# Spacing indirect gathers by a memset on GpSimd, and ranking the last tiles sooner, in a fused attention and mixture-of-experts kernel

**Profiler page.** The page is one execution under the profiler, slowest core; times in us unless marked ns, Lnnn a source line. Parts: engine busy times, 40 slices in busy tenths (PEclk is TensorE's granted clock), DMA queues, the critical chain, the costliest instruction groups (busy, mean ns, idle before and its releaser), DMA issues.

```text
span 220.7 us, 5210 instructions
## 1 busy us (share of the span) xinstructions
PE 207.9 (94%) x1684; PEld 168.7 (76%) x1684; DVE 144.6 (66%) x467; ACT 111.4 (50%) x350; POOL 106.3 (48%) x145
## 2 busy tenths in 40 slices
PE   7789999999999879959999999999999999999993
PEld 2457767776556338759899989999999999999982
DVE  6267445458478968834676776666666666668895
ACT  2425545344452936725555555555655556544431
POOL 7301222321252477177566565657676650777620
PEclk9999999999999999988999999999999999999999
DMA  5599999999311145677888998998875762233222
GB/s 147 158 308 277 287 300 261 245 245 240 82 58 25 59 108 142 215 214 204 240 275 260 242 283 254 256 271 265 250 206 144 186 174 75 74 95 85 85 48 95
DMA packets 37725, 41.03 MB, mean 186 GB/s; under 512 B 3874, under 2 KB 35044, under 8 KB 37700
## 3 DMA queue, kind: packets, MB, share of 16 engines
q1 hardware_dynamic: 32932, 27.21, 44.4%
q0 software_dynamic: 4048, 12.98, 22.8%
q10 hardware_dynamic: 720, 0.52, 0.8%
HBM read 32.97 MB, written 7.74 MB: 184 GB/s over the span
## 4 chain that ended last, share of the span: by engine, by line
PE 77%; DVE 8%; DMA 6%; issue 4%; ACT 2%; POOL 2%; ACTq 0%; DVEq 0%; POOLq 0%
PE bank L757 15%; PE scores L773 11%; PE scores L746 9%; PE bank L746 9%; PE scores L736 6%; PE bank L541 5%; PE bank L556 4%; PE scores L522 3%; PE bank L779 3%; DMA gate_w<-in_ctx_dram 3%; PE bank L485 2%; PE bank L504 2%; PE scores L517 2%; DMA gate_w<-xn_dram,slot_token 2%; DMA xe<-xn_dram,slot_token 2%
## 5 line engine op out<-in xcount | busy, mean ns | idle before, releaser
L465 POOL DMA_INDIRECT gate_w<-xn_dram,slot_token x56 | 58.5, 1045 | 35.0 <-PE bank L746 11.1
L962 ACT ACTIVATE gate_w<-scores,gate_w 128x256 f32<-128x256 f32 x56 | 26.5, 473 | 41.3 <-PE scores L773 41.3
L757 PE MATMUL bank<-y_high,scatter 128*128 128x256 f32 x156 | 45.1, 317 | 0.8 <-DVE y_low L1270 0.8
L757 PE MATMUL bank<-y_low,scatter 128*128 128x256 f32 x156 | 39.9, 283 | 0.0
L773 PE MATMUL scores<-down_all,work 96*128 96x256 f32 x128 | 38.7, 384 | 0.0
L428 POOL TENSOR_SCALAR_AFFINE_SELECT gate_w<-gate_w 128x256 f32<-128x256 f32 x32 | 12.2, 406 | 44.7 <-ACT gate_w L870 44.7
L757 PEld LDWEIGHTS bank<-y_high,scatter 128*128 128x128 f32 x156 | 29.8, 191 | 3.2 <-issue 1.2
L1265 DVE TENSOR_SCALAR scatter<-tokens,slot_token 128x256 fp32r<-128x256 f32 (+1 forms) x64 | 24.6, 385 | 10.4 <-PE bank L757 9.4
L757 PEld LDWEIGHTS bank<-y_low,scatter 128*128 128x128 f32 x156 | 30.0, 192 | 0.1
L1268 DVE CAST y_high<-gate_w 128x256 fp32r<-128x256 f32 x56 | 18.2, 325 | 17.7 <-ACT gate_w L962 17.2
L946 ACT COPY work<-scores 128x256 f32<-128x256 f32 x64 | 23.3, 365 | 7.0 <-PE scores L736 6.9
(11 more groups left out here) (191 smaller groups left out, 326.9 us busy)
## 6 DMA issues: line engine op xcount, KB each, us to landing
gate_w<-_L_ffn_gate_up_proj_dram SPq DMA_DIRECT2D x8, 768.0 KB, 10.9
down_all<-in_L_ffn_down_proj_dram SPq DMA_DIRECT2D x16, 384.0 KB, 9.8
gate_w<-_L_ffn_gate_up_proj_dram SPq DMA_DIRECT2D x32, 192.0 KB, 4.1
ye_dram<-gate_w SPq DMA_DIRECT2D x42, 128.0 KB
gate_w<-xn_dram,slot_token POOLq DMA_INDIRECT x56, 4.2
ye_dram<-xe SPq DMA_DIRECT2D x5, 128.0 KB
x_sb<-in_x_dram SPq DMA_DIRECT2D x2, 256.0 KB, 4.9
ye_dram<-xn SPq DMA_DIRECT2D x3, 128.0 KB
```

The source lines that it names most:

```text
L465: pool.indirect_dma_start(out=rows, out_offset=None, in_=xn2_dram, in_offset=bass.IndirectOffsetOnAxis(ap=slot_token[:, e:e + 1], axis=0), ...
L757: last = nc.tensor.matmul(bank[6 + t // 2][:, t % 2 * H:t % 2 * H + H], scatter[e % 2][:, t * P:t * P + P], (y_high, y_low)[part][e % 2][: ...
L962: nc.scalar.activation(y_of(e), y_bank(e)[:, 0:H], ACT.Copy, scale=weight_of(e)).then_inc(y_done, 1)
```

**Old kernel.**

| what | value |
| --- | --- |
| time before, median of 3 runs | 223.75 us (223.03 to 223.81) |
| the profiled execution's own time | 222.41 us |
| its span, first to last instruction | 220.7 us |
| TensorE matmuls busy | 207.9 us, 94% |
| VectorE busy | 144.6 us, 66% |
| ScalarE busy | 111.4 us, 50% |
| GpSimd busy | 106.3 us, 48% |
| mean granted TensorE clock | 0.991 |

**Task.**

```python
x = x + tanh(g_xattn[0]) * attention(layernorm(x), ctx, Wq, Wkv, Wout)     # 2 x 256 tokens, H = 256
h = layernorm(x).reshape(-1, H)
topw, topi = top_k(softmax(h @ router_weight.T), 8)
topw = topw / topw.sum(-1)
pos = place of each (token, choice) among the tokens of its expert, in token order
xe = zeros((64, 128, H)).at[topi.flat, pos].set(repeat(h, 8), mode='drop')  # at most 128 tokens an expert
g, u = split(einsum('ech,ehf->ecf', xe, gate_up), 2)                        # 2 x 96 columns
ye = einsum('eci,eih->ech', silu(g) * u, down)
x = x + tanh(g_ffn[0]) * sum over choices of topw * ye[expert, pos]
```

**Change tried.** Single searches go from nine to seven, so the ranked search also gives columns 7 and 8. The marking of ranks and places of batch 1 and the two matmul groups that use them move to earlier steps. The wait of gathers for TensorE's progress is cut to the one that the reuse of memory needs; instead GpSimd fills 384 unused columns with zeros before each gather but the first and waits until that is done. Scatters of the first 24 experts come at an earlier step.

```diff
-SINGLES = 9
+SINGLES = 7
-LEAD = 5
-GAIN = 6
+PAUSE = 384
...
+        pause = take(PAUSE)
...
         def spread_in(e):
-            return e + max(2, 6 - e // 6)
+            return e + max(2, 4 - e // 4)
...
                 if e >= XE_SEMS:
                     pool.wait_ge(xe_in[e % XE_SEMS], 16 * (e // XE_SEMS))
-                if e >= SINGLES:
-                    pool.wait_ge(gu_mm, max(free_after, e - LEAD - (e - SINGLES) // GAIN))
+                if free_after:
+                    pool.wait_ge(gu_mm, free_after)
+                if e:
+                    pool.memset(pause, 0.0).then_inc(paused, 1)
+                    pool.wait_ge(paused, e)
                 pool.indirect_dma_start(
...
-                if s in (5, 6):
-                    find_ranked(s - 3)
+                if s in (2, 3):
+                    find_ranked(s)
...
             mark_slots(FIRST_FOUND)
+            mark_experts(1, 0)
             for s in range(E + 3):
...
-                if s == 2:
-                    mark_experts(1, 0)
+                if s == 0:
+                    mark_experts(1, 1)
+                elif s == 1:
+                    mark_places(2)
+                elif s == 2:
+                    mark_places(3)
                 elif s == 3:
-                    mark_experts(1, 1)
-                elif s == 4:
-                    mark_places(2)
-                elif s == 5:
-                    mark_places(3)
-                elif s == 6:
                     read_ranked()
```

More of the change, by code:

```diff
@@ L252, in flamingo_moe @@
             sem(n) for n in ("places_known", "distances", "ranked_act", "ranked_done", "ranked_mm", "all_slots"))
+        paused = sem("paused")
         xe_in = [sem(f"xe_in{i}") for i in range(XE_SEMS)]
```

**Predicted.** Where the change acts, TensorE was taken as bound by the token gathers. Scatters 1.0, expert 10 sooner 0.9 and clock 1.5, less 0.5 of small waits, made about 2.9 us less: 220.8 us, range 218.8 to 224.3.

**Effect.** The kernel now needs 2.8% more time.

The changed kernel takes 229.44 us (median; 226.67 to 232.24) against 222.52 us for the kernel before in the same comparisons: a ratio of 1.028, 95% interval 1.0221 to 1.034, so it is slower. (The ratio leaves out executions that were in a slower state, among them the profiled one, so it is not just the quotient of the medians; the third experiment's profile, which was not in that state, shows the same pitch of gathers.) The profiled execution took 230.32 us, with a span of 228.6 us.

A forecast was written before the change was run, and what follows sets the result against it.

The forecast's parts named there:

- The stall of 2.56 us near 96 us: TensorE's idle time before expert 9's rows; to be spread over experts 2 to 9 in pieces under 0.5 us.
- the clock loss: Granted clock of only 0.67 over the 4 us after that stall; 1.3 to 1.7 us should be saved.
- The earlier scatters: On TensorE, about two more scatters run in the spread waits and are done when expert 10 is turned: 1.0 us.
- A gather with its memset takes 1.8 us: On GpSimd: memset about 0.43 us, gather 1.0 to 1.07, issue 0.3; pitch 1.8 us where 1.31 was possible.
- Later scatters and the tail only shift: Work behind the first experts, to the kernel's end: it only moves in time, with no term in the sum.
- The way to a slower kernel: Pitch 2.05 us on GpSimd, gather 50 landing near 182.5 us, not 177; about 228 us; chance of slower 0.16.

The follow-up runs named there:

- third experiment: The changed kernel with VectorE's additions of gathered rows two steps later and nothing else moved; 230.29 us, ratio 1.0347 to the kernel before.

**Why the prediction was wrong.**

**The main cause, as measured.** The change turned GpSimd from an engine with slack into the one that sets the end. It now needs 1.94 us for each token gather (1.23 gather, 0.44 memset, 0.27 semaphore), so the last of the 64 starts at 198.33 us instead of 179.34. The sixteen gathers of result rows stand behind them in GpSimd's program, and so the last of those starts at 220.31 us instead of 209.93; the final additions on VectorE wait for it. With the old pacing put back alone (a wait for TensorE's progress ahead of each gather, no memset), the kernel took 220.29 us (0.9898 of before) instead of 229.44 (1.028). With the memset narrowed to 32 columns (144 ns) it took 221.91 us in one run.

**The forecast: 220.8 us, range 218.8 to 224.3. Measured: 229.44 us.** Its steps:

- *The stall of 2.56 us near 96 us would be spread over experts 2 to 9, expert 10 turned 0.9 us sooner and the clock loss saved: 2.9 us less.* This gain failed by itself, apart from the loss. In the changed kernel the ranked slots come 3.0 us sooner, but experts 7 and 8 now wait for them too: TensorE waits 2.33 us for expert 7, and expert 10 is turned at 100.51 us against 98.61. With the subtraction cut short, which brought the pitch to 1.74 us, the waits for rows did come in eight pieces of at most 0.7 us, and the clock from 96 to 100 us was 1.00 instead of 0.67; still expert 10 was turned at 100.18 us, expert 30 only 0.7 us sooner than before, and the time was 0.9984 of before. The earlier scatters pay a little later on: with the old pacing, expert 30 is turned 1.6 us sooner than before.
- *A gather with its memset takes 1.8 us.* This is the term that was mis-sized. The memset was right (0.44 us for 0.43), the semaphore too (0.27 for 0.3), but the gather is 1.23 us and not 1.0 to 1.07. The estimate took the gather's length from rows in which it had fallen into gaps of VectorE's work, though the same trace has gathers of 1.12 to 1.25 us where they start under VectorE's subtraction. The 0.14 us between 1.8 and 1.94 makes 63 x 0.14 = 8.8 us by the last token gather.
- *Later scatters and the tail only shift.* This step failed. It put at nothing what a later end of the token gathers does to the work behind them on GpSimd. The row gathers are in the same program, and the kernel before shows their slack: 6.97 us of idle time ahead of the first. The token gathers ended 19.0 us later against a slack of 7. (The forecast's own pitch of 1.8 us already puts the last token gather near 189.9 us, 10.6 us later and past that slack; with the pitch measured at 1.74 us, in the run with the short subtraction, the last row gather started at 209.24 us and the tail did not suffer.)
- *The way to a slower kernel was a pitch of 2.05 us, with TensorE waiting for the rows of gather 50, 228 us.* The time was nearly right, by luck, since the place was not (and the trace before has expert 50 turned at 178.03 us, not near 177): behind expert 7 TensorE waits only 0.3 us in all for token rows, and at expert 60 the kernel is only 2.4 us behind. The rest comes behind it, from the row gathers.

**Why the gather grew.** In the changed kernel GpSimd and VectorE fall into step, cycle after cycle. Their timeline for one cycle:

```profile
141.32 0.42 DVE L1273 TENSOR_TENSOR y_low<-gate_w,y_high 128x256 fp32r<-128x256 f32 x1
...
141.40 1.23 POOL L469 DMA_INDIRECT gate_w<-xn_dram,slot_token  x1 [0.27 <-POOL work L467]
...
141.82 0.90 DVE L1268 TENSOR_SCALAR scatter<-tokens,slot_token 128x256 fp32r<-128x256 f32 x1
...
142.63 0.44 POOL L467 MEMSET work<- 128x384 f32 x1
142.64 0.58 DVE L1271 CAST y_high<-gate_w 128x256 fp32r<-128x256 f32 x1
```

The subtraction has 0.34 us to go when the gather starts, and the gather takes 0.22 us more than its 1.01. Then the scatter matrix of VectorE, 0.35 us before, ends only 0.09 us behind the gather (142.72 against 142.63), and the cast behind it ends 0.15 us behind the memset. So each engine holds up the other: VectorE's own work (third figure) from 110 to 190 us rises from 54.85 to 78.48 us of 80, here before and after:

```profile
110.00:190.00 80.00, 80.00 (x551) 73.69 (x550) 54.85 (x180) 46.84 (x164) 47.52 (x46) 1.00 0.76 219
```

```profile
110.00:190.00 80.00, 80.00 (x541) 71.55 (x540) 78.48 (x171) 46.85 (x165) 68.61 (x83) 1.00 0.76 215
```

When the subtraction was cut to 32 columns, with the memset in place, the gathers fell back to a mean of 1.02 us, the pitch to 1.74, and the time to 221.64 us (0.9984 of before). When instead the scatter matrix and the cast were given a two-operand form that no gather holds up, VectorE's load fell just as far, the gathers stayed at 1.19 us and the time at 226.42. By the ratios, the memset's pacing costs about 8.5 us (1.028 less 0.9898, of 222.5), and about 6.6 of them are gone with that one instruction cut short (1.028 less 0.9984). Of these, 4.6 lie between these two runs, in which VectorE's load is the same (58.8 and 58.3 us of 80), so VectorE's load as such does not explain them; the other 2.0 went with the two-operand forms, which also brought the pitch from 1.94 to 1.87 us, and what share of them is VectorE's load is not shown.

The Trainium skill has this conflict on its page "SBUF — State Buffer", section "Who interferes with whom": a VectorE instruction with two inputs in SBUF contends with a GpSimd instruction that reads SBUF, and VectorE's two-port forms (cast, tensor_scalar) contend with GpSimd at large. The trace agrees on both, as far as a gather, which takes its row numbers from SBUF, counts as such a reading instruction: 1.23 us against 1.01 for the gather, 0.90 against 0.35 us for the tensor_scalar. Had the rule been applied, VectorE's program around each gather would have been the place to look for the pitch.

**What VectorE's wait was.** TensorE stood 2.12 us at expert 61, with a granted clock of 0.83 over the 10 us around it, since VectorE waited for gathered rows. With VectorE's additions moved two steps later this stall was gone, and the time was 230.29 us: no gain. The last row gather still started at 220.66 us.

What is left open: why the memset with the short subtraction (221.64 us) still gives nothing over before while the old pacing gives 1.0%. By the turns of TensorE, 0.8 us of it is there already at expert 10 (100.18 against 99.35 us): with the memsets, the gather of expert 9 starts at 93.43 us instead of 92.09. No run isolates it.

**What to carry to other kernels.**

Before an instruction is added to an engine that looks half idle (48% here), follow its whole program to the end and find the smallest slack on it: here it was 7 us, ahead of the last sixteen gathers, and 63 memsets of 0.44 us with 0.27 us of semaphore each, some 45 us, use many times that. A delay made by work on an engine costs that engine's time, while a wait on another engine's progress only uses idle time. And take the length of an instruction from a stretch with the same neighbours: a gather of 1.01 us became 1.23 us because the new pacing put its start under a two-operand instruction of VectorE.

**What the runs showed of the hardware.**

- The delay that VectorE gives a gather depends on where the gather starts. In the changed kernel those that began with about 0.3 us of a two-operand subtraction ahead took 1.22 to 1.23 us, most of those that began clear of it 1.01. The loss was the rest of that instruction less some 0.12 us (0.34 to 0.22, and with the two-operand forms 0.31 to 0.18). It does not need a memset ahead: in the kernel before, gathers with 0.25 us of the subtraction left took 1.12 or 1.13 us, and one with 0.38 us left 1.25.
- How long a gather holds up VectorE was not the same with and without a memset ahead of it. In the kernel before, a scatter matrix or cast that began up to 0.44 us into a gather ran at full speed:

```profile
97.89 1.01 POOL L465 DMA_INDIRECT gate_w<-xn_dram,slot_token  x1 [0.31 <-issue]
98.00 0.35 DVE L1265 TENSOR_SCALAR scatter<-tokens,slot_token 128x256 fp32r<-128x256 f32 x1 [0.27 <-PE bank L757]
98.27 0.28 DVE L1268 CAST y_high<-xe 128x256 fp32r<-128x256 f32 x1
```

  With a memset of 384 columns ahead of each gather and the subtraction cut short, scatter matrices that began 0.16 to 0.59 us into a gather took 0.51 to 0.94 us and ended about 0.1 us behind it:

```profile
110.71 1.01 POOL L469 DMA_INDIRECT gate_w<-xn_dram,slot_token  x1 [0.27 <-POOL work L467]
110.89 0.92 DVE L1268 TENSOR_SCALAR scatter<-tokens,slot_token 128x256 fp32r<-128x256 f32 x1
```

  The same section of the Trainium skill has the first to issue keep the ports for its whole instruction. The second pair of rows fits that; the first does not, since the cast starts 0.38 us into a gather of 1.01 us and is not held up, and the measurement decides. What makes the difference is open.
- Two engines that do not wait for each other can keep step all the same: from 110 to 190 us of the changed kernel GpSimd waited for its own memsets alone and VectorE for TensorE once (0.9 us), and the gathers kept to a pitch of 1.94 us, with 1.22 or 1.23 us for nearly each. With the two-operand forms, 1.19 us of gather, 0.43 of memset and 0.27 of semaphore made 1.89 us, which is also TensorE's step from one expert to the next there; without the overlap the pitch was 1.74. That the conflicts at the gather's start keep this step is argued from these rows, not shown apart.
